# Layer norm in eight groups measured one ahead, router product with tokens on the output partitions, one addition moved, and one head loop for three engines

## The chip, the cores and the metric

The kernel runs on one core of one Trainium2 chip. A core has five instruction streams that run beside one another and meet only at semaphores: TensorE (PE in the profile, its weight loads PEld), VectorE (DVE), ScalarE (ACT), GpSimd (POOL) and SyncE (SP). SyncE issues most DMAs; GpSimd issues the indirect ones. The metric is the device time of one execution, in microseconds (us).

## What is computed

A parallel block: the input is normalised once, and both an attention layer and a mixture-of-experts layer work on the result; both are added to the input. There are 4096 tokens (2 batches of 2048) of width 256, 16 heads of 64, and 32 experts of which each token takes 8.

```python
xn = (x - mean(x)) / sqrt(var(x) + 1e-5)                  # per token

Q, K, V = xn @ W_Q + b_Q, xn @ W_K + b_K, xn @ W_V + b_V  # per head
attn = softmax(Q @ K.T / 8) @ V @ W_O + b_O               # summed over heads

scores = sigmoid(xn @ router_weight.T)                    # 4096 x 32
idx = top_k(scores + e_score_correction_bias, 8)
w = scores[idx] / sum(scores[idx]) * 2.5
# each expert keeps its first 512 tokens
routed = sum over the token's experts of w * down(silu(min(g, 7)) * clip(u, -7, 7))
shared = (silu(xn @ shared_gate.T) * (xn @ shared_up.T)) @ shared_down.T

out = x + attn + routed + shared
```

All arithmetic is in 32-bit floats, up to queries and keys, which are kept as a rounded high part and a low part.

## The kernel before

Three functions follow one another: `project_and_route`, `run_experts` and `attend`. Each writes one instruction stream per engine by hand, and the order of the lines in a stream is the order in which that engine works. A wait holds back everything behind it in the same stream.

`project_and_route` works on tiles of 128 tokens (NT = 32 of them) and on chunks of 512 tokens (NC = 8 chunks of TPC = 4 tiles).

The norm (L346 to L361): SyncE loads x in four DMAs of eight tiles. VectorE takes each group in turn: `bn_stats` per tile (L349), `bn_aggr` per tile (L353), a wait for GpSimd, which adds epsilon and takes the power -1/2 (L265, L268), and then one `tensor_scalar` per tile (L358) that makes `xn`. At the end of each chunk it raises `xn_done`.

The router (L475 to L509): for each chunk TensorE transposes `xn` (eight 128 by 128 transposes, L498), ScalarE copies them out to `xnT` (L311), and TensorE multiplies with the router weights as stationary operand (L478): 32 output partitions, one per expert, and 512 columns, one per token. ScalarE takes the sigmoid into `score_T` (L305). TensorE turns the scores back with four small transposes a chunk (L486, `turn_scores`), two chunks later. When all are turned, ScalarE copies them to `score` (L317) and raises `score_done`. TensorE starts on queries and keys after that.

The routing (L372 to L432): VectorE adds the output bias `bo` to all of x (L374, one instruction of 8192 elements per partition), which the shared expert adds in much later (L444). Then come the bias on the scores (L378), top 8, the counts per expert, and the table `index` of slots (`index_done`), and then the gains (L429 to L432, eight rounds of three instructions).

Queries and keys (L523 to L534): a chunk has 16 units of 128 rows. TensorE makes a unit in one of four PSUM banks (L528). ScalarE writes the high part (L325, one of four buffers, free when the unit four before has been stored) and a full copy (L329, one of two buffers). GpSimd subtracts the two into the low part (L274), and SyncE stores both (L211). The first three chunks (ROUTED = 3) run like this, unrolled, while VectorE does the routing; between them SyncE writes zeros into the expert buffer (L199). After them GpSimd scatters the tokens to their experts (L289), 256 indirect DMAs, and the other engines work on the shared expert (L337, L439, L444, L539, L554, in a loop over the chunks, each chunk stored from one buffer, L221), on the other five chunks and on V. The loads for the first experts wait for the end of the scatter.

`attend` works through 32 heads, 16 of each batch, with 16 slots each. `slots(b, h)` lists what each slot does; work that lags (the product with V, the output projection) belongs to the head before. Scores (L1110), their maximum (L1239), the exponential (L1193) and a block transpose (L1256) follow one another per tile; SyncE exchanges the blocks of a group of four tiles by twelve DMAs (L934). TensorE runs `over_heads`: for each batch the first head unrolled, a loop over pairs of heads for 1 to 14, and the last head unrolled. ScalarE, VectorE and GpSimd run `over_single_heads`, the same with one head per turn:

```python
for b in range(B):
    for s in slots(b, 0): body(b, 0, s)
    with nc.Fori(1, H - 1, engines=[eng.engine], hint_back_edge=True) as h:
        for s in slots(b, (h,)): body(b, (h,), s)
    for s in slots(b, H - 1): body(b, H - 1, s)
```

So heads 0, 15, 16 and 31 are written out and heads 1 to 14 and 17 to 30 are loops, on every engine. At the change of batch (head 16) SyncE stores the accumulator `acc` of the first batch and loads that of the second (`renew`), and GpSimd waits for those loads.

## Time and profile before

| | us |
|---|---|
| median of three timed runs | 3158.5 |
| lowest and highest | 3153.64, 3159.38 |
| the profiled execution, first to last instruction (span) | 3342.4 |
| norm, router, and routing until the scatter's first copy | 0 to 146.0 |
| scatter's indirect DMAs | 147.5 to 513.3 |
| first expert loads issued | 717.5 |
| first attention scores | 964.9 |
| one attention head in a loop | 72.6 |

The profile is of one execution, the only time of which is its span. Rows of a timeline give the start, the duration, the engine, the line of the kernel, the operation, what it writes and reads, how often it comes in a row, and in brackets how long the engine stood idle before it and what ended that. "issue" there means that it waited for nothing that the profile shows. "SPq" rows are DMAs being issued by SyncE, not their landing.

### The profile page before, as it was taken

How to read it: one execution, taken by the hardware profiler on the slowest of the kernel's cores; microseconds unless marked ns; L12 is line 12 of the kernel's file. 1: busy time of each engine (PE TensorE's matmuls, PEld its weight loads, DVE VectorE, ACT ScalarE, POOL GpSimd, SP SyncE). 2: the span in 40 equal slices, each digit the busy share in tenths (PEclk: the TensorE clock that was granted, in tenths of full speed). 3: DMA queues.
4: the chain of work that ended last, by engine and by line, in shares of the span. 5: the costliest groups of instructions: out<-in, count | busy, mean ns of one | idle time of the engine just before them, and what ended most of it. 6: DMA issues, size and time to landing. Idle time of an engine off the chain costs nothing.

```text
span 3342.4 us, 53910 instructions
## 1 busy us (share of the span) xinstructions
PE 3124.5 (93%) x13443; PEld 1609.9 (48%) x13444; DVE 2625.2 (79%) x2773; ACT 1965.3 (59%) x3797; POOL 2101.7 (63%) x2148
## 2 busy tenths in 40 slices
PE   7965659999979999999999999999999999999998
PEld 3433323445544555555555555455555555555554
DVE  8600013433359999999999999999999999999995
ACT  4500003203447777777777777677777777777775
POOL 4877771001126777777777777667777777777776
PEclk9987769999989999999999999999999999999999
DMA  8810017776658988879899888898888889888987
GB/s 315 326 66 23 17 42 283 252 178 209 229 155 227 227 226 215 220 202 222 225 223 225 215 217 204 210 253 221 225 220 217 214 209 221 225 223 218 219 204 182
DMA packets 318996, 685.52 MB, mean 205 GB/s; under 512 B 120749, under 2 KB 170680, under 8 KB 318544
## 3 DMA queue, kind: packets, MB, share of 16 engines
q1 hardware_dynamic: 289744, 626.48, 71.1%
q0 software_dynamic: 29184, 58.22, 5.4%
q8 instruction: 32, 0.52, 0.1%
q14 instruction: 36, 0.29, 0.0%
HBM read 198.37 MB, written 159.51 MB: 107 GB/s over the span
## 4 chain that ended last, share of the span: by engine, by line
PE 64%; DMA 2%; SPq 1%; DVE 1%; issue 1%; POOL 1%; ACT 0%; POOLq 0%; ACTq 0%
PE at_ps L1110 26%; PE at_ps L1142 25%; PE at_ps L1157 8%; PE at_ps L1123 5%; DMA at_moved<-at_blocks 1%; SPq L934 1%; DVE at_half_max L1239 1%; DVE at_blocks L1256 1%; DMA out<-ahead_acc 0%; POOL at_moved L1052 0%; POOL ahead_acc L1067 0%; ACT at_prob L1193 0%; DMA ahead_acc<-base 0%; SPq L783 0%; POOL ahead_acc L1044 0%
## 5 line engine op out<-in xcount | busy, mean ns | idle before, releaser
L1193 ACT ACTIVATE at_prob<-at_ps,at_neg_max 128x1024 f32<-128x1024 f32 x1024 | 1150.4, 1123 | 323.7 <-DVE at_neg_max L1244 284.5
L1239 DVE TENSOR_REDUCE at_half_max<-at_ps 128x1 f32<-128x1024 f32 x1024 | 1202.2, 1215 | 26.6 <-PE at_ps L1110 25.2
L1256 DVE STREAM_TRANSPOSE at_blocks<-at_prob 128x1792 f32<-128x1792 f32 x512 | 1043.1, 2037 | 5.9 <-DMA at_moved<-at_blocks 3.2
L1052 POOL COPY at_moved<-at_blocks 32x1792 f32<-32x1792 f32 x512 | 858.2, 1676 | 159.2 <-DVE at_blocks L1256 61.0
L1110 PE MATMUL at_ps<-ahead_k_hl,ahead_q_hh 128*128 128x512 f32 x2048 | 854.1, 417 | 22.9 <-ACT at_prob L1193 16.2
L1142 PE MATMUL at_ps<-at_moved,at_v 128*64 128x512 f32 x3584 | 863.2, 595 | 6.9 <-DMA at_moved<-at_blocks 6.9
L1110 PE MATMUL at_ps<-ahead_k_hl,ahead_q_ll 128*128 128x512 f32 x2048 | 809.4, 395 | 0.0
L1067 POOL TENSOR_TENSOR ahead_acc<-ahead_acc,at_scaled 128x256 f32<-128x256 f32 x512 | 376.5, 735 | 228.0 <-ACT at_scaled L1205 105.6
L1110 PEld LDWEIGHTS at_ps<-ahead_k_hl,ahead_q_hh 128*128 128x128 f32 x2048 | 388.6, 190 | 96.9 <-ACT at_prob L1193 24.2
L1142 PEld LDWEIGHTS at_ps<-at_moved,at_v 128*64 128x64 f32 x3584 | 262.5, 138 | 354.5 <-issue 299.6
L1205 ACT ACTIVATE at_scaled<-at_ps,at_inv 128x256 f32<-128x256 f32 x512 | 242.9, 474 | 316.2 <-PE at_ps L1157 263.0
L1110 PEld LDWEIGHTS at_ps<-ahead_k_hl,ahead_q_ll 128*128 128x128 f32 x2048 | 389.3, 190 | 68.1
L1157 PE MATMUL at_ps<-ahead_dn,ahead_xe 128*64 128x256 f32 x2048 | 334.6, 405 | 3.7 <-ACT at_scaled L1205 2.4
L289 POOL DMA_INDIRECT xbuf<-pr_ebase,pr_stage_i x256 | 249.9, 976 | 100.2 <-issue 73.8
L1123 PEld LDWEIGHTS at_ps<-keep_ident,at_prob 128*128 128x128 f32 x1024 | 104.3, 141 | 413.7 <-issue 364.9
L648 POOL DMA_DIRECT2D ye<-ahead_acc x32 | 24.3, 758 | 424.2 <-ACT ahead_acc L665 421.0
L1123 PE MATMUL at_ps<-keep_ident,at_prob 128*128 128x128 f32 x1024 | 225.2, 302 | 1.2 <-ACT at_scaled L1205 1.2
L1193 ACT ACTIVATION_READ_ACCUMULATOR at_prob<-at_ps,at_neg_max 128x1 f32 x1024 | 204.8, 200 | 0.0
L1157 PEld LDWEIGHTS at_ps<-ahead_dn,ahead_xe 128*64 128x64 f32 x2048 | 102.7, 135 | 189.7 <-issue 185.5
L337 ACT ACTIVATE pr_score<-pr_ps 128x512 f32<-128x512 f32 x32 | 19.1, 597 | 296.3 <-remote 239.4
L1181 ACT COPY at_turned_sb<-at_ps 128x256 f32<-128x256 f32 x512 | 186.7, 365 | 9.1 <-PE at_ps L1123 9.1
L539 PE MATMUL pr_ps<-pr_xnT,pr_wg 128*128 (+1 forms) x128 | 79.9, 749 | 110.1 <-DVE pr_tables L439 72.8
(112 smaller groups left out, 2783.7 us busy)
## 6 DMA issues: line engine op xcount, KB each, us to landing
at_moved<-at_blocks SPq DMA_DIRECT2D x1536, 224.0 KB
ahead_k_hl<-k_parts SPq DMA_DIRECT2D x64, 512.0 KB, 8.2
ahead_q_hh<-q_parts SPq DMA_DIRECT2D x128, 256.0 KB, 4.3
ahead_q_ll<-q_parts SPq DMA_DIRECT2D x128, 256.0 KB, 6.1
xbuf<-pr_zeros SPq DMA_DIRECT2D x32, 512.0 KB, 3.9
q_parts<-pr_part_hi SPq DMA_DIRECT2D x64, 256.0 KB
q_parts<-pr_part_lo SPq DMA_DIRECT2D x64, 256.0 KB
k_parts<-pr_part_hi SPq DMA_DIRECT2D x64, 256.0 KB
```

Of the source, the lines that this page charges most:

```text
L289: nc.gpsimd.indirect_dma_start(out=scr["xbuf"][:, :], out_offset=bass.IndirectOffsetOnAxis(ap=stage_i[:, q, k:k + 1], axis=0), in_=stage_x ...
L1052: nc.gpsimd.tensor_copy(moved[r * 32:(r + 1) * 32, parity, r, :, :, :], blocks[r * 32:(r + 1) * 32, parity, r, :, :, :]).then_inc(diag_don ...
L1067: nc.gpsimd.tensor_tensor(acc[:, t, :], acc[:, t, :], scaled_sb[:, t % RING, :], ALU.add).then_inc(added, 1)
L1110: last = nc.tensor.matmul(ps[:, bank, :], q[:, g % 2, j * P:(j + 1) * P], k_hl[:, side, c * CH:(c + 1) * CH], start=first, stop=not first)
L1123: last = nc.tensor.transpose(ps[:, TURN_BANK, j * P:(j + 1) * P], prob[:, s["s"] % 2, t * P:(t + 1) * P], keep["ident"][:, :])
L1142: last = nc.tensor.matmul(ps[side:side + DH, PV_BANK, :], v[:, t, :], p_T, start=(place == 0 and n < 2), stop=(place == GT - 1 and n >= le ...
L1157: last = nc.tensor.matmul(ps[side:side + DH, TURN_BANK, 0:D], oT[:, g % 2, j * P + side:j * P + side + DH], wo[:, s["out_side"], :], start ...
L1181: nc.scalar.copy(turned_sb[:, parity, :, :, j, :], ps[:, TURN_BANK, 0:TURNED * P].rearrange("p (t r c) -> p t r c", r=QD, c=32)).then_inc( ...
L1193: nc.scalar.activation(prob[:, i % 2, half * 1024:(half + 1) * 1024], ps[:, banks[0]:banks[1], :].rearrange("p b c -> p (b c)"), ACT.Exp, ...
L1205: nc.scalar.activation(scaled_sb[:, t % RING, :], ps[:, TURN_BANK, 0:D], ACT.Identity, scale=inv[:, t:t + 1]).then_inc(scaled, 1)
L1239: nc.vector.tensor_reduce(half_max[:, i % 2, half:half + 1], ps[:, banks[0]:banks[1], :], AX.XY, ALU.max).then_inc(max_step, 1)
L1256: nc.vector.transpose(blocks[:, parity, :, j, :, :].rearrange("p c t k -> p t c k"), prob[:, (s["s"] - 1) % 2, 0:MOVED * P].rearrange("p ( ...
```

## The change

x is loaded in eight DMAs of four tiles. The norm runs in eight groups, one a chunk, and VectorE measures group c before it normalises group c - 1. The router product has the transposed tokens as stationary operand and the router weights (32 columns) as moving operand, one product per tile and half of the width, so the scores come out with tokens on the partitions; the sigmoid writes them straight to `score`. The turned scores, their copy and the semaphores for both are gone. TensorE waits for the seventh sigmoid ahead of the queries and for the eighth ahead of the fourth unit, which takes the last bank. VectorE's addition of `bo` stands behind the index. In attention TensorE, ScalarE and VectorE run heads 1 to 30 of both batches in one loop (TensorE two heads per turn, the other two one). GpSimd keeps `over_single_heads`, and SyncE's stream isn't touched there.

```diff
-            for g in range(4):
-                sp.dma_start(x_sb[:, g * XG:(g + 1) * XG, :],
...
+            for c in range(NC):
+                sp.dma_start(x_sb[:, c * TPC:(c + 1) * TPC, :],
+                             io["x"][c * CH:(c + 1) * CH, :].rearrange("(t p) d -> p t d", p=P)
+                             ).then_inc(x_loaded[c], 16)
...
-            for g in range(4):
-                tiles = slice(g * XG, (g + 1) * XG)
-                wait_apart(pool, moments_done, g + 1, pool_waits)
+            for c in range(NC):
+                tiles = slice(c * TPC, (c + 1) * TPC)
+                wait_apart(pool, moments_done, c + 1, pool_waits)
...
             def sigmoid(c):
                 act.wait_ge(logits_done, c + 1)
-                wait_pos(act, scores_turned, c - 1)
-                nc.scalar.activation(score_T[:, c % 2, :], ps[0:E, 6 + c % 2, :], ACT.Sigmoid
+                nc.scalar.activation(score[:, c * TPC:(c + 1) * TPC, :],
+                                     ps[:, 6 + c % 2, 0:TPC * E].rearrange("p (t e) -> p t e", e=E), ACT.Sigmoid
                                      ).then_inc(sigmoid_done, 1)
...
-            for half in range(2):
-                act.wait_ge(scores_turned, (half + 1) * NC // 2)
-                nc.scalar.copy(score[:, half * 16:half * 16 + 16, :],
-                               ps[:, 4 + half, :].rearrange("p (t e) -> p t e", e=E)).then_inc(score_done, 1)
...
+            def measure(c):
+                dve.wait_ge(x_loaded[c], 16)
+                tiles = range(c * TPC, (c + 1) * TPC)
                 for t in tiles:
                     last = nc.vector.bn_stats(stats[:, t, :], x_sb[:, t, :])
                 last.then_inc(stats_done, 1)
-                dve.wait_ge(stats_done, g + 1)
+                dve.wait_ge(stats_done, c + 1)
                 for t in tiles:
                     last = nc.vector.bn_aggr(moments[:, t, :], stats[:, t, :])
                 last.then_inc(moments_done, 1)
-                dve.wait_ge(moments_done, g + 1)
-                dve.wait_ge(rstd_done, g + 1)
-                for t in tiles:
+
+            def normalise(c):
+                dve.wait_ge(moments_done, c + 1)
+                dve.wait_ge(rstd_done, c + 1)
+                for t in range(c * TPC, (c + 1) * TPC):
                     last = nc.vector.tensor_scalar(xn[:, t, :], x_sb[:, t, :], moments[:, t, 0:1],
                                                    rstd[:, t:t + 1], ALU.subtract, ALU.mult)
...
+            measure(0)
+            for c in range(1, NC):
+                measure(c)
+                normalise(c - 1)
+            normalise(NC - 1)
...
-            link(nc.vector.tensor_tensor(x_sb[:, :, :], x_sb[:, :, :],
-                                         bo[:, :].unsqueeze(1).to_broadcast([P, NT, D]), ALU.add))
-
-            dve.wait_ge(score_done, 2)
+            dve.wait_ge(sigmoid_done, NC)
             link(nc.vector.tensor_tensor(key[:, :, :], score[:, :, :],
...
             dve.wait_ge(index_done, 1)
 
+            link(nc.vector.tensor_tensor(x_sb[:, :, :], x_sb[:, :, :],
+                                         bo[:, :].unsqueeze(1).to_broadcast([P, NT, D]), ALU.add))
             for k in range(K):
...
-                for k in range(DK):
-                    last = nc.tensor.matmul(ps[0:E, 6 + c % 2, :], wr[:, k, :], xnT[:, k, c * CH:(c + 1) * CH],
-                                            start=(k == 0), stop=(k == DK - 1))
+                for j in range(TPC):
+                    t = c * TPC + j
+                    for k in range(DK):
+                        last = nc.tensor.matmul(ps[:, 6 + c % 2, j * E:(j + 1) * E], xnT[:, k, t * P:(t + 1) * P],
+                                                wr[:, k, :], start=(k == 0), stop=(k == DK - 1))
                 last.then_inc(logits_done, 1)
-
-            def turn_scores(c):
...
-            pe.wait_ge(score_done, 2)
+            pe.wait_ge(sigmoid_done, NC - 1)
             def qk(c):
                 for n, u, is_key, pair in qk_units(c):
                     w = wk if is_key else wq
+                    if isinstance(c, int) and n == 3:
+                        pe.wait_ge(sigmoid_done, NC)
...
         def over_heads(eng, body):
...
+            for s in slots(0, 0):
+                body(0, 0, s)
+            with nc.Fori(0, B * H // 2 - 1, engines=[eng.engine], hint_back_edge=True) as i:
+                for u in (1, 2):
+                    for s in slots(0, (i, u)):
+                        body(0, (i, u), s)
+            for s in slots(B - 1, H - 1):
+                body(B - 1, H - 1, s)
+
+        def over_each_head(eng, body):
+            for s in slots(0, 0):
+                body(0, 0, s)
+            with nc.Fori(1, B * H - 1, engines=[eng.engine], hint_back_edge=True) as h:
+                for s in slots(0, (h,)):
+                    body(0, (h,), s)
+            for s in slots(B - 1, H - 1):
+                body(B - 1, H - 1, s)
...
-            over_single_heads(act, body)
+            over_each_head(act, body)
...
-            over_single_heads(dve, body)
+            over_each_head(dve, body)
```

## Rows read from the trace of the kernel before

**Rows 1.** The page: the chain that ended last, shares of the span by engine.

```profile
PE 64%; DMA 2%; SPq 1%; DVE 1%; issue 1%; POOL 1%; ACT 0%; POOLq 0%; ACTq 0%
```

**Rows 2.** Windows: us, busy time (instructions) of each engine, granted clock, DMA share, GB/s.

```profile
100.00:120.00 20.00, 18.92 (x43) 7.36 (x42) 19.73 (x12) 12.79 (x21) 18.32 (x11) 1.00 1.02 390
```

**Rows 3.** Timeline, first group of the norm: start us, us, engine, line, operation.

```profile
6.97 2.71 DVE L349 BATCH_NORM_STATS2 pr_stats<-pr_x 128x6 f32<-128x256 f32 x8 [4.83 <-DMA pr_x<-in_x]
9.71 0.64 DVE L353 BATCH_NORM_AGGREGATE pr_moments<-pr_stats 128x2 f32<-128x6 f32 x8
...
10.79 1.68 POOL L268 TENSOR_TENSOR pr_rstd<-pr_veps,pr_minus_half 128x8 f32<-128x8 f32 x1
...
12.59 2.67 DVE L358 TENSOR_SCALAR pr_xn<-pr_x,pr_moments,pr_rstd 128x256 f32<-128x256 f32 x8 [2.24 <-POOL pr_rstd L268]
```

**Rows 4.** Timeline, TensorE in the norm and router stage.

```profile
14.12 3.64 PE L498 MATMUL pr_ps<-keep_ident,pr_xn 128*128 128x128 f32 x16 [14.12 <-DVE pr_xn L358]
...
22.18 0.86 PEld L498 LDWEIGHTS pr_ps<-keep_ident,pr_xn 128*128 128x128 f32 x8 [2.60 <-DVE pr_xn L358]
...
23.20 1.90 PE L478 MATMUL pr_ps<-pr_xnT,pr_wr 128*32 128x512 f32 x4
...
25.04 0.43 PE L486 MATMUL pr_ps<-keep_ident,ahead_xe 32*128 32x32 f32 x4
```

**Rows 5.** Timeline, end of the norm and first query product.

```profile
37.05 2.68 DVE L358 TENSOR_SCALAR pr_xn<-pr_x,pr_moments,pr_rstd 128x256 f32<-128x256 f32 x8 [2.17 <-POOL pr_rstd L268]
...
39.76 8.69 DVE L374 TENSOR_TENSOR pr_x<-pr_x,pr_bo 128x8192 f32<-128x8192 f32 x1
...
48.70 1.95 PE L528 MATMUL pr_ps<-pr_xnT,pr_wq 128*128 128x512 f32 x4 [0.77 <-ACT pr_score L317]
```

**Rows 6.** DMA queues, first 60 us: GB/s in 40 slices of 1.5 us.

```profile
GB/s 0 78 300 352 371 355 347 349 348 373 421 426 421 421 404 407 415 363 398 414 423 415 421 423 412 426 412 113 11 0 0 0 0 0 0 0 339 291 406 377
```

**Rows 7.** Timeline, GpSimd's subtractions beside VectorE, alone and together.

```profile
52.03 1.27 POOL L274 TENSOR_TENSOR pr_part_lo<-ahead_xe,pr_part_hi 128x512 fp32r<-128x512 f32 x1 [15.10 <-ACT ahead_xe L329]
...
95.43 5.17 POOL L274 TENSOR_TENSOR pr_part_lo<-ahead_xe,pr_part_hi 128x512 fp32r<-128x512 f32 x3 [1.28 <-ACT ahead_xe L329]
...
96.06 2.17 DVE L431 TENSOR_TENSOR pr_tables<-pr_tables,pr_weight 128x1024 f32<-128x1024 f32 x1
```

**Rows 8.** Timeline, ScalarE's copies of two units, steady part.

```profile
121.76 0.69 ACT L325 ACTIVATE pr_part_hi<-pr_ps,pr_bq 128x512 fp32r<-128x512 f32 x1 [1.42 <-DMA q_parts<-pr_part_lo]
...
125.84 0.69 ACT L325 ACTIVATE pr_part_hi<-pr_ps,pr_bq 128x512 fp32r<-128x512 f32 x1 [1.44 <-DMA q_parts<-pr_part_lo]
```

**Rows 9.** Waits from 140 to 520 us: who for whom, total, times, longest us.

```profile
DVE pr_key L444 <- remote: 146.6, 6, 37.3
```

**Rows 10.** Timeline, VectorE's first shared-expert product.

```profile
146.69 0.69 DVE L439 TENSOR_TENSOR pr_tables<-pr_score,pr_ps 128x512 f32<-128x512 f32 x1 [10.79 <-ACT pr_score L337]
```

**Rows 11.** Windows from head to head (13 to 17), columns as in rows 2.

```profile
1910.86:1983.44 72.58, 72.58 (x355) 37.76 (x353) 71.87 (x69) 53.76 (x109) 53.82 (x55) 1.00 0.87 223
1983.44:2057.34 73.90, 72.79 (x355) 37.64 (x353) 71.97 (x69) 53.87 (x109) 53.91 (x55) 1.00 0.85 208
2057.34:2136.37 79.03, 75.47 (x354) 38.83 (x353) 72.01 (x69) 53.68 (x109) 57.01 (x58) 0.96 0.86 212
2136.37:2209.89 73.52, 72.97 (x355) 37.85 (x354) 71.68 (x69) 53.55 (x109) 53.22 (x54) 1.00 0.86 237
2209.89:2287.13 77.24, 74.52 (x355) 38.12 (x354) 72.09 (x69) 54.02 (x109) 52.19 (x54) 0.98 0.92 232
```

**Rows 12.** Timeline, stalls in heads 15 to 17, and instruction DMA (2100 to 2125).

```profile
2115.25 1.11 ACT L1193 ACTIVATE at_prob<-at_ps,at_neg_max 128x1024 f32<-128x1024 f32 x1 [4.48 <-issue]
...
2116.51 0.80 PE L1110 MATMUL at_ps<-ahead_k_hl,ahead_q_hh 128*128 128x512 f32 x1 [3.56 <-ACT at_prob L1193]
...
2238.48 1.98 PE L1142 MATMUL at_ps<-at_moved,at_v 128*64 128x512 f32 x4 [2.35 <-DMA at_moved<-at_blocks]
...
q8 instruction: 1, 0.02, 0.3%
```

More of the change, by code:

```diff
@@ L167, in project_and_route @@
         block = stack.enter_context(nc.Block())
-        XG = NT // 4
         ZR = SLOTS // P // 4
@@ L344, in _ @@
             nc.vector.memset(zeros, 0.0).then_inc(zero_made, 1)
-            for g in range(4):
-                tiles = range(g * XG, (g + 1) * XG)
-                dve.wait_ge(x_loaded[g], 16)
+            def measure(c):
+                dve.wait_ge(x_loaded[c], 16)
+                tiles = range(c * TPC, (c + 1) * TPC)
                 for t in tiles:
@@ L476, in logits @@
                 wait_pos(pe, sigmoid_done, c - 1)
-                for k in range(DK):
-                    last = nc.tensor.matmul(ps[0:E, 6 + c % 2, :], wr[:, k, :], xnT[:, k, c * CH:(c + 1) * CH],
-                                            start=(k == 0), stop=(k == DK - 1))
-                last.then_inc(logits_done, 1)
-            def turn_scores(c):
-                pe.wait_ge(sigmoid_done, c + 1)
-                for t in range(c * TPC, (c + 1) * TPC):
-                    last = nc.tensor.transpose(ps[:, 4 + t // 16, (t % 16) * E:(t % 16 + 1) * E],
-                                               score_T[:, c % 2, t % TPC * P:(t % TPC + 1) * P],
-                                               keep["ident"][0:E, 0:E])
-                last.then_inc(scores_turned, 1)
+                for j in range(TPC):
[3 more added lines that the diff above has]
+                                                wr[:, k, :], start=(k == 0), stop=(k == DK - 1))
+                last.then_inc(logits_done, 1)
             pe.wait_ge(consts_made, 1)
@@ L880, in over_heads @@
         def over_heads(eng, body):
-            for b in range(B):
-                for s in slots(b, 0):
-                    body(b, 0, s)
-                with nc.Fori(0, H // 2 - 1, engines=[eng.engine], hint_back_edge=True) as i:
-                    for u in (1, 2):
-                        for s in slots(b, (i, u)):
-                            body(b, (i, u), s)
-                for s in slots(b, H - 1):
-                    body(b, H - 1, s)
+            for s in slots(0, 0):
[14 more added lines that the diff above has]
+                body(B - 1, H - 1, s)
         def over_single_heads(eng, body):
```

16 lines of the change are left out of this document (3 added, 13 removed).

## The prediction

> **What bounds the kernel now.** I read the page first. TensorE holds 64% of the chain that ended last, no other name over 2% [rows 1], so a stage counts only by the time at which it lets TensorE go on. The change touches two places, so the next views are timelines of the first 150 us and windows from head to head.
>
> The norm runs in four groups of eight token tiles. In each, VectorE takes 2.71 us of statistics and 0.64 us of aggregation, then waits 2.24 us for GpSimd's 1/sqrt (1.68 us of it is the power), then normalises for 2.67 us [rows 3]. The fourth normalisation ends at 39.7 us, and the first query product starts at 48.7 us [rows 5]; between them lie the last transposes, router products, turned scores and copies. The routing addition L374 (8.69 us) runs just there, beside an idle GpSimd [rows 5].
>
> From there to 146 us the three first query/key chunks are produced, 48 units of 2.04 us (two units lie 4.08 us apart, and ScalarE waits each time for a store to land [rows 8]). The DMA engines are full at 390 GB/s [rows 2]. So this stage is bound by its stores, and it ends earlier only as far as its stores start earlier. They have room: DMA traffic stops at about 42 us and resumes at about 54 us [rows 6]. What follows (the scatter, the shared expert, the other chunks, V) starts when this stage ends and moves with it.
>
> The attention heads take 72.58 us each while all engines are in their loops, TensorE busy throughout (head 13 in [rows 11]). Heads 14 to 17 take 73.90, 79.03, 73.52 and 77.24 us [rows 11]. That is 13.4 us over four normal heads. In head 15 ScalarE stands for 4.48 us with nothing to wait for, a block of instruction DMA falls into that time, and TensorE waits 3.56 us for it; its clock is granted at 0.96 over that head, part of it at the lower of its two levels, 1.2 GHz [rows 11, 12]. In head 17 TensorE waits 2.35 us for a block exchange [rows 12], a DMA that SyncE issues late behind the stores and loads of the accumulator.
>
> **The execution.** The profiled span is 3342.4 us and has no other time beside it; the three timed runs have a median of 3158.5 us, 183.9 us less. The shared-expert stage has such an amount of waiting in it: VectorE alone waits 146.6 us there, six times, for its base store [rows 9], ScalarE as well. I take it that the timed runs lack most of that. Neither edited place lies in it, so I apply the differences to 3158.5 us in whole microseconds.
>
> **Norm, part by part.** x arrives in eight pieces. The first megabyte was there at 6.97 us [rows 3], and at some 350 GB/s [rows 6] half of it is there 1.5 us earlier, at 5.5 us. Measuring one group ahead lets GpSimd's 2.24 us run beside VectorE work: from the second group on, a group's normalisation and the next measurement (1.3 + 1.7 us, halves of rows 3) lie between. Only the first and the last normalisation can wait, at most 0.5 and 0.9 us. VectorE's work is 4 x (2.71 + 0.64 + 2.67) = 24.1 us, and twice as many groups add some 0.8 us of pipeline ends. So the norm ends at 5.5 + 24.1 + 0.8 + 0.9 = 31.3 us.
>
> **Router product.** Before, a chunk costs TensorE 1.90 us of products and 0.43 us of turning scores [rows 4]. Now the tokens are the weights: eight products a chunk, each split in two as the 1.90 us row shows (4 instructions for 2 products), so 16 loads of 128 columns with 32 moving columns behind each. No row shows this form. Its nearest row is the transposes' load, 0.86 us for eight, 0.108 us each [rows 4]; 16 give 1.72 us, with ends 1.8 us. The upper end is the pace of the first sixteen transposes, 3.64 us [rows 4], so 3.6 us a chunk. I take 1.8 us, since after the first pieces the transposes go at the faster pace. TensorE then needs 1.09 + 1.8 = 2.9 us a chunk against VectorE's 3.0, so it hardly falls behind; but its first pieces are slow. From 10.9 us it does three groups of transposes and one router product by some 20 us, and 5 x 1.09 + 7 x 1.8 = 18.1 us are left. The first query product starts at about 38.3 us instead of 48.7: 10.4 us earlier, rounded to 10.5. The score copies of ScalarE and the turned scores are gone from that path. The empty DMA stretch caps this gain at 12 us; at 3.6 us a chunk it is lost (third rival). The waits on the sigmoid ahead of units 0 and 3 cost nothing: the seventh sigmoid is over while the last router product runs.
>
> **The moved addition.** It isn't free where it goes. Behind the index, VectorE runs it while GpSimd subtracts the low parts. Three such subtractions in a row, 1.27 us each alone, take 5.17 us beside VectorE's two-input additions and products, one of which takes 2.17 us [rows 7]. Each waits for the other for up to a whole instruction. For 8.69 us of one instruction GpSimd then stands still, and behind its subtraction wait SyncE's stores of that unit, TensorE's bank and ScalarE's buffer. The stores in flight cover at most four units, 4 x 2.04 = 8.2 us, so the stage loses between 0.5 and 8.7 us. About half of the four have landed at any time, which leaves some 3.2 us of cover: 5.5 us lost. VectorE's own lateness is hidden: its first shared-expert product came after 10.79 us of idle time [rows 10], and VectorE's routing, too, starts some 10 us earlier.
>
> The Trainium skill says of this ("SBUF — State Buffer", section Who interferes with whom) that a VectorE instruction with two SBUF inputs and a GpSimd instruction that reads SBUF exclude each other for the whole instruction. The rows agree; by a plain sharing of bandwidth the loss would be near the lower bound.
>
> **Heads.** TensorE, ScalarE and VectorE now stay in one loop from head 1 to 30, so they fetch no new code in heads 15 to 17. This removes head 15's excess of 6.45 us and about half of head 16's 0.94: 7 us. GpSimd and SyncE still leave their loops and still renew the accumulator, so heads 14 and 17 keep their 1.3 and 4.7 us. The bounds are 3.6 us (the wait alone) and 13.4 us (everything). Two more loop turns cost nothing: a looped head takes 72.58 us with its turn.
>
> **Sum.** -10.5 + 5.5 - 7.0 = -12.0 us, so 3158.5 - 12 = 3146.5 us.
>
> **The rivals.**
> First, the addition doesn't hold the stores up, because enough of them are in flight (the lower bound): -10.5 + 0.5 - 7 = -17, 3141.5 us. For it: four buffers; against it: ScalarE waits for a landing at each second unit [rows 8].
> Second, the norm gains nothing because GpSimd's 1/sqrt now runs beside VectorE and shuts it out as in rows 7, 1.94 us a group. The norm ends at 46.8, the query product starts at 51.8 us, 3.1 us later: +3.1 + 5.5 - 7 = +1.6, 3160.1 us. Against it: the instructions that were shut out in rows 7 read two tiles; normalising reads one, and its 256 elements take as long as their statistics, 0.33 us [rows 3]. The Trainium skill ("VectorE: DVE Perf Modes", section Mode 2×_2P) lets a float32 tensor_scalar between SBUF tiles take both ports, and by that this rival would hold.
> Third, TensorE bounds the norm at 3.6 us of router product a chunk: the product starts at 10.9 + 8 x 4.7 + 3.6 = 52 us, some 3 us later, 3160 us; at half that excess 3155 us.
> Fourth, the change doesn't do what it says in the heads: code for SyncE and GpSimd is what holds them up. Then -10.5 + 5.5 = -5, 3153.5 us.
> Fifth, slower: the shared expert's single base buffer gets caught behind the scatter in timed runs as it does in the profile. One such wait was up to 37.3 us [rows 9]; -12 + 37 = +25, 3183.5 us. It decides as soon as one more of the eight stores is caught. Against it: scatter and shared expert move together.
>
> **How the numbers follow.** Chances: forecast 0.50 (alone 3141 to 3152), first 0.20, second 0.08, third 0.09, fourth 0.08, fifth 0.05. The range 3135 to 3157 takes in the forecast, the first, the fourth and half of the third, and leaves out under 0.2. A measurement of this kernel can tell about 0.2%, 6.3 us, from no change. Faster by more: nearly all of the forecast and the first, 0.70; within: 0.24; slower: 0.06.
>
> **What would show it.** In the profile of the changed kernel: VectorE without idle time between groups until about 31 us; 16 loads a chunk at about 0.11 us; the first query product near 38 us; one subtraction of some 10 us beside the moved addition and a hole of some 5 us in the DMA rate there; the scatter's first copy near 141 instead of 146 us; heads 15 and 16 at 72.6 us, 14 and 17 unchanged. I am wrong if normalising rows lengthen beside GpSimd, if loads take 0.2 us, if no subtraction is stretched, or if head 15 keeps its wait.

## The result

Beside each other, 14 runs each, the kernel before takes 3158.56 us (3153.64 to 3161.64) and the changed one 3164.68 us (3160.72 to 3168.58): a ratio of 1.0021, 95% interval 1.0014 to 1.0028. The change costs 6.1 us; the forecast was 12 us less than before. The profiled execution of the changed kernel has a span of 3159.9 us and a time of 3161.59 us, so 1.7 us lie around the span. Its line numbers are four to eleven lower than those of before in the norm and routing and three lower in the heads; only the router product has the same one. L352 normalises, L489 transposes, L478 multiplies with the router weights, L517 the query and key products, L317 the high part, L270 GpSimd's subtraction, L424 the moved addition, L279 the scatter's first copy.

VectorE's side of the norm came as forecast. Timeline of the changed kernel, VectorE's and GpSimd's second group and VectorE's last normalisation, to set beside [rows 3]:

```profile
6.76 1.37 DVE L341 BATCH_NORM_STATS2 pr_stats<-pr_x 128x6 f32<-128x256 f32 x4
8.17 0.38 DVE L345 BATCH_NORM_AGGREGATE pr_moments<-pr_stats 128x2 f32<-128x6 f32 x4
8.46 1.35 DVE L352 TENSOR_SCALAR pr_xn<-pr_x,pr_moments,pr_rstd 128x256 f32<-128x256 f32 x4
...
9.01 1.05 POOL L264 TENSOR_TENSOR pr_rstd<-pr_veps,pr_minus_half 128x4 f32<-128x4 f32 x1
...
28.13 1.38 DVE L352 TENSOR_SCALAR pr_xn<-pr_x,pr_moments,pr_rstd 128x256 f32<-128x256 f32 x4 [0.35 <-POOL pr_rstd L264]
```

No row waits for GpSimd but the last, for 0.35 us, and the norm ends at 29.5 us. Normalising beside GpSimd's power (8.46 and 9.01) takes 1.35 us, and 1.38 us at the end of the norm with GpSimd idle: it isn't held up.

TensorE is what failed. Timeline of the changed kernel, TensorE, an early chunk and the end of the stage, to set beside [rows 4, 5]:

```profile
12.96 1.94 PE L489 MATMUL pr_ps<-keep_ident,pr_xn 128*128 128x128 f32 x8 [1.05 <-DVE pr_xn L352]
14.69 3.46 PE L478 MATMUL pr_ps<-pr_wr,pr_xnT 128*128 128x32 f32 x16
...
43.03 1.95 PE L489 MATMUL pr_ps<-keep_ident,pr_xn 128*128 128x128 f32 x8
44.77 6.88 PE L478 MATMUL pr_ps<-pr_wr,pr_xnT 128*128 128x32 f32 x32
51.46 3.45 PE L517 MATMUL pr_ps<-pr_xnT,pr_wq 128*128 128x512 f32 x4
54.75 1.88 PE L517 MATMUL pr_ps<-pr_xnT,pr_wk 128*128 128x512 f32 x4
```

In the kernel before, the first router product and the transposes that follow it:

```profile
17.69 2.83 PE L478 MATMUL pr_ps<-pr_xnT,pr_wr 128*32 128x512 f32 x4
...
22.18 1.09 PE L498 MATMUL pr_ps<-keep_ident,pr_xn 128*128 128x128 f32 x8 [1.65 <-DVE pr_xn L358]
```

Eight transposes take 1.95 us from the first chunk to the last, where before they fell to 1.09 us after the first chunks; sixteen router products take 3.46 us. That is about half pace, and it ends only during the first products of 512 columns (3.45 us, then 1.88). The windows show that TensorE did not rest (columns as in [rows 2], the engines in the order PE, PEld, DVE, ACT, POOL):

```profile
20.00:30.00 10.00, 10.00 (x49) 10.00 (x50) 9.06 (x37) 2.87 (x7) 4.02 (x6) 1.00 1.03 403
30.00:40.00 10.00, 10.00 (x49) 10.00 (x50) 0.00 (x0) 2.87 (x6) 0.00 (x0) 1.00 1.02 417
40.00:50.00 10.00, 10.00 (x50) 10.00 (x49) 0.00 (x0) 2.31 (x5) 0.00 (x0) 1.00 0.12 47
```

It works without a pause, VectorE idles from 29.5 us on, and from 42 us the DMA engines do too. The clock column says 1.00 here only because the trace holds no clock event ahead of 54.5 us, where the upper level begins; the durations tell the level.

Then the moved addition. Timeline, VectorE, GpSimd and TensorE's next product, and windows of four microseconds around it:

```profile
99.16 8.69 DVE L424 TENSOR_TENSOR pr_x<-pr_x,pr_bo 128x8192 f32<-128x8192 f32 x1
...
99.92 9.06 POOL L270 TENSOR_TENSOR pr_part_lo<-ahead_xe,pr_part_hi 128x512 fp32r<-128x512 f32 x1 [1.40 <-ACT ahead_xe L321]
...
109.03 3.69 PE L517 MATMUL pr_ps<-pr_xnT,pr_wq 128*128 128x512 f32 x4 [8.02 <-POOL pr_part_lo L270]
```

```profile
100.00:104.00 4.00, 1.00 (x3) 0.17 (x1) 4.00 (x1) 1.84 (x3) 4.00 (x1) 1.00 1.01 389
104.00:108.00 4.00, 0.00 (x0) 0.00 (x0) 3.97 (x2) 0.00 (x0) 4.00 (x1) 0.71 0.05 17
108.00:112.00 4.00, 2.97 (x4) 1.42 (x5) 3.97 (x2) 1.95 (x3) 4.00 (x3) 0.50 0.35 131
112.00:116.00 4.00, 4.00 (x10) 1.62 (x10) 3.93 (x4) 2.63 (x4) 4.00 (x3) 0.94 1.01 386
```

One subtraction of 1.27 us takes 9.06 us, the stores run dry (17 GB/s), TensorE waits 8.02 us for it, and its clock falls to the lower level (0.50).

### The profile page after: what moved, and what is told of

It reads as the page before. It is cut to its first block, busy times and chain, and to the rows that moved or that the text cites. A ratio compares the mean times of both kernels' runs of the same rounds, so it can differ in the third digit from the quotient of the medians.

```text
span 3159.9 us, 54293 instructions
## 1 busy us (share of the span) xinstructions
PE 3088.0 (98%) x13507; PEld 1622.0 (51%) x13508; DVE 2628.2 (83%) x2773; ACT 1961.1 (62%) x3795; POOL 2111.9 (67%) x2156
## 4 chain that ended last, share of the span: by engine, by line
PE 70%; DVE 1%; DMA 1%; SPq 1%; issue 0%; ACT 0%; POOL 0%; DVEq 0%; ACTq 0%; POOLq 0%
PE at_ps L1107 28%; PE at_ps L1139 27%; PE at_ps L1154 9%; PE at_ps L1120 6%; SPq L931 1%; DMA at_moved<-at_blocks 1%; DVE at_half_max L1236 1%; DVE at_blocks L1253 1%; DMA out<-ahead_acc 0%; ACT at_scaled L1202 0%; SPq L772 0%; DVE at_neg_max L1241 0%; ACT at_prob L1190 0%; POOL ahead_acc L1064 0%; SPq L779 0%
## 5 line engine op out<-in xcount | busy, mean ns | idle before, releaser
L1236 DVE TENSOR_REDUCE at_half_max<-at_ps 128x1 f32<-128x1024 f32 x1024 | 1201.8, 1214 | 18.0 <-PE at_ps L1107 16.9
L1029 POOL DMA_INDIRECT ahead_gu<-ye,at_g_index x128 | 132.4, 1034 | 77.6 <-POOL at_g_gain L1025 28.2
L1029 POOL DMA_INDIRECT ahead_xe<-ye,at_g_index x128 | 131.0, 1023 | 58.8 <-issue 29.9
```

Of the source, the lines that this page charges most:

```text
L1029: nc.gpsimd.indirect_dma_start(out=row(k), out_offset=None, in_=scr["ye"][:, :], in_offset=bass.IndirectOffsetOnAxis(ap=g_index[:, k:k + 1 ...
L1236: nc.vector.tensor_reduce(half_max[:, i % 2, half:half + 1], ps[:, banks[0]:banks[1], :], AX.XY, ALU.max).then_inc(max_step, 1)
```

## The experiments

Where a median stands without a ratio of its own beside it, its runs of the kernel before on the same chip are at 3157.10 us (first four experiments), 3157.66 us (next four) or 3156.52 us (last four). "First high part" is ScalarE's first L317 (L325 before). Medians of kernels that were measured apart are also compared by their ratios to the kernel before, since its own median moves by up to 2 us.

The expectations name runs by labels: a2_heads is "The heads alone", a3_add_back "The addition at its old place", a4_old_router "The old router form", b1_add_back_old_router "Both undone", b3_warm_add_back "TensorE brought to the upper level first", b4_warm_kept "The upper level kept with one product a chunk", and d2_kept_again is b4_warm_kept once more.

### The kernel before, once more

> The kernel before, profiled once more, since its first profiled execution has a span of 3342.4 us, 184 us over its timed runs. Theory: what was too long lies in the shared expert between 141 and 481 us alone; a span near 3157 us, the first query product at 48.7 us, the scatter's first copy at 146.0 us, the heads again 2377.5 us with heads 14 to 17 at 73.9, 79.0, 73.5 and 77.2 us. In the changed kernel the scatter's first copy came at 157.3 us, 11.3 us later, and the heads took 2367.8 us, 9.7 us less: +1.6 us, while the medians differ by 6.1 us. This profile is to show in which stage the other 4.5 us lie. Rival: heads 15 to 17 of the first profile were disturbed as its shared expert was; then the heads take about 2368 us here and the change gained nothing in them.

Time 3154.3 us, span 3152.7 us. Timeline, ScalarE's first high part and GpSimd's first copy of the scatter; then the changed kernel's same two:

```profile
50.86 0.69 ACT L325 ACTIVATE pr_part_hi<-pr_ps,pr_bq 128x512 fp32r<-128x512 f32 x1 [2.14 <-PE pr_ps L528]
...
146.12 0.19 POOL L283 COPY pr_stage_i<-keep_index 128x8 uint32<-128x8 uint32 x1
```

```profile
54.95 0.69 ACT L317 ACTIVATE pr_part_hi<-pr_ps,pr_bq 128x512 fp32r<-128x512 f32 x1 [2.99 <-PE pr_ps L517]
...
157.31 0.19 POOL L279 COPY pr_stage_i<-keep_index 128x8 uint32<-128x8 uint32 x1
```

The surplus of the first profile was mostly in the shared expert: its last base is made at 311.4 us here, at 482.8 us there, 171.4 of the 189.7 us between the spans. Another 14.6 us lie between there and the heads and 3.7 us in the heads. The heads begin at 778.9 us here and at 792.1 us in the changed kernel. The difference can now be laid out against the forecast, this execution against the changed one:

| | before | changed | difference | forecast |
|---|---|---|---|---|
| first high part (norm, router) | 50.9 | 55.0 | +4.1 | -10.5 |
| from there to the scatter's first copy | 95.3 | 102.4 | +7.1 | +5.5 |
| from there to the first attention scores | 632.8 | 634.8 | +2.0 | 0 |
| the heads to the end | 2373.8 | 2367.8 | -6.0 | -7.0 |
| sum | 3152.7 | 3159.9 | +7.2 | -12.0 |

Three quarters of the miss are the first line: 14.6 of 19.2 us. The third line isn't a cost of the change that any row shows: it lies between 632.8 and 635.7 us in all profiles below, with and without each part. The rival is refuted for head 15 (78.91 us here again), but the theory missed too: the heads take 2373.8 us, between its 2377.5 and the rival's 2368, with head 14 at 72.62 and head 17 at 75.64 us.

### The heads alone

> The kernel before with the change of the heads alone: TensorE, ScalarE and VectorE in one loop over heads 1 to 30. Theory: the heads go from 2377.5 to 2367.8 us as in the two profiles, so 3158.6 - 9.7 = 3148.9 us, a ratio of 0.997; head 15 at 72.6 us. Rival (the long heads of the first profile were a disturbance of that execution): 3158.6 us, a ratio of 1.000.

```diff
 # the kernel before, with over_heads and over_each_head of the changed kernel
-            over_single_heads(act, body)
+            over_each_head(act, body)
...
-            over_single_heads(dve, body)
+            over_each_head(dve, body)
```

3155.93 us, ratio 0.9997 (0.9988 to 1.0006): no gain that can be measured. Windows of heads 15, 17 and 31 (the last with the end of the kernel), first of the kernel before, then of this one:

```profile
1870.01:1948.92 78.91, 75.42 (x354) 38.83 (x353) 72.01 (x69) 53.62 (x109) 57.61 (x58) 0.96 0.85 213
...
2022.44:2098.08 75.64, 73.02 (x355) 37.54 (x354) 72.12 (x69) 53.97 (x109) 49.76 (x52) 1.00 0.94 241
3043.98:3152.68 108.70, 96.52 (x484) 48.04 (x483) 75.62 (x73) 63.71 (x131) 76.43 (x80) 0.99 0.73 182
```

```profile
1870.36:1942.93 72.57, 72.57 (x355) 37.76 (x354) 71.86 (x69) 53.70 (x109) 57.75 (x58) 1.00 0.89 222
...
2015.80:2093.22 77.42, 74.72 (x354) 38.47 (x353) 72.31 (x69) 54.07 (x109) 51.77 (x54) 0.98 0.93 232
3036.73:3150.64 113.91, 98.31 (x484) 48.48 (x483) 75.74 (x73) 63.94 (x131) 76.39 (x80) 0.97 0.68 172
```

Head 15 gives 6.3 us, as forecast, and head 31 takes 5.2 us of it back, head 17 1.8 us. In head 31 ScalarE stood 2.03 us with nothing to wait for in the kernel before, earlier in the head's work; now it stands as it stood in head 15 of [rows 12], 53.4 us into the head both times:

```profile
3094.63 1.11 ACT L1201 ACTIVATE at_prob<-at_ps,at_neg_max 128x1024 f32<-128x1024 f32 x1 [4.47 <-issue]
...
3095.89 0.49 PE L1118 MATMUL at_ps<-ahead_k_hl,ahead_q_hh 128*128 128x512 f32 x1 [3.54 <-ACT at_prob L1201]
```

### The addition at its old place

> The changed kernel with one part undone: the addition of the output bias stands again ahead of the routing, where VectorE waits for the sigmoids in any case. Theory (the 8.69 us addition stopped GpSimd's subtractions, and the DMA engines moved nothing for some 5 us): the routed stage gets 7.0 us shorter, the changed kernel's 11.3 us of lateness at the scatter minus the 4.3 us by which its first bias copy already was late; 3164.7 - 7.0 = 3157.7 us; no window of 100:115 with under 380 GB/s; first query product still at 51.5 us. Rival (TensorE's late start alone makes the time, the stall is caught up later): 3164 to 3165 us.

```diff
             dve.wait_ge(weights_loaded, N_WEIGHTS * 16)
+            link(nc.vector.tensor_tensor(x_sb[:, :, :], x_sb[:, :, :],
+                                         bo[:, :].unsqueeze(1).to_broadcast([P, NT, D]), ALU.add))
             dve.wait_ge(sigmoid_done, NC)
...
-            link(nc.vector.tensor_tensor(x_sb[:, :, :], x_sb[:, :, :],
-                                         bo[:, :].unsqueeze(1).to_broadcast([P, NT, D]), ALU.add))
             for k in range(K):
```

3158.95 us, ratio to before 1.0004 (0.9995 to 1.0014), so 5.7 us under the changed kernel's 3164.68 (5.4 us by the ratios). The addition runs from 30.4 to 39.1 us, in VectorE's idle time. Windows at the place where it had been:

```profile
100.00:104.00 4.00, 3.33 (x8) 1.25 (x7) 3.90 (x4) 2.63 (x5) 2.99 (x2) 1.00 1.03 393
104.00:108.00 4.00, 3.38 (x8) 1.14 (x7) 3.97 (x3) 2.60 (x5) 3.96 (x3) 1.00 1.02 389
```

The hole is gone; from the first high part (55.53 us, the first query product at 51.73) to the scatter's first copy (152.14) it is 96.6 us instead of 102.4. The rival falls: 5.8 us of the 7.1 are the addition.

### The old router form

> The changed kernel with another part undone: the router product again with experts on the output partitions, its scores turned by TensorE; norm in eight groups, the late addition and the heads stay. Theory (the form with tokens as weights holds TensorE at half its pace, 1.95 us for eight transposes and 3.46 us for sixteen router products): with 512-column products the pace doubles within the first chunks as before, 1.09 + 1.90 + 0.43 = 3.4 us a chunk; the norm ends at 29.5 us on VectorE, the first query product starts at about 41 us instead of 51.5, and the time falls by some 10 us to 3154 us. Rival (the norm in eight groups, not the form of the router product, keeps TensorE slow): transposes stay at 1.95 us for eight, the first query product comes after 50 us and the time stays at 3163 to 3165 us.

```diff
-                for j in range(TPC):
-                    t = c * TPC + j
-                    for k in range(DK):
-                        last = nc.tensor.matmul(ps[:, 6 + c % 2, j * E:(j + 1) * E], xnT[:, k, t * P:(t + 1) * P],
-                                                wr[:, k, :], start=(k == 0), stop=(k == DK - 1))
+                for k in range(DK):
+                    last = nc.tensor.matmul(ps[0:E, 6 + c % 2, :], wr[:, k, :], xnT[:, k, c * CH:(c + 1) * CH],
+                                            start=(k == 0), stop=(k == DK - 1))
...
 # with turn_scores, score_T, ScalarE's two copies and their semaphores as before
```

3154.63 us, 10 us under the changed kernel (8.5 us by the ratios), ratio to before 0.9994 (0.9985 to 1.0003). Timeline of TensorE:

```profile
13.03 1.94 PE L503 MATMUL pr_ps<-keep_ident,pr_xn 128*128 128x128 f32 x8 [1.05 <-DVE pr_xn L359]
14.90 3.03 PE L483 MATMUL pr_ps<-pr_xnT,pr_wr 128*32 128x512 f32 x4
17.86 1.09 PE L503 MATMUL pr_ps<-keep_ident,pr_xn 128*128 128x128 f32 x8
18.89 1.90 PE L483 MATMUL pr_ps<-pr_xnT,pr_wr 128*32 128x512 f32 x4
...
40.96 1.95 PE L533 MATMUL pr_ps<-pr_xnT,pr_wq 128*128 128x512 f32 x4 [0.77 <-ACT pr_score L316]
```

The pace doubles during the first router product of 512 columns, and the first query product comes at 41.0 us, as expected. The rival falls: the norm in eight groups doesn't keep TensorE slow. The addition still costs: from the first high part (42.96) to the scatter (144.90) it is 101.9 us.

### Both undone

> The changed kernel with the router product in its old form and the addition at its old place; the norm in eight groups and the heads stay. Theory (each of the two parts costs what its own run showed, and they add): the first query product at 41 us and the first bias copy at 43 us as in a4_old_router, 7.9 us ahead of the kernel before, and 95 us from there to the scatter's first copy as in the kernel before, so the scatter near 138 us; 3157.1 - 7.9 - 1.2 (the heads alone) = 3148 us. Rival (the earlier start is eaten by the stores or by a late routing, since a4_old_router gained only 2.5 us on the kernel before): scatter at 144 to 146 us, 3154 to 3156 us.

```diff
-            link(nc.vector.tensor_tensor(x_sb[:, :, :], x_sb[:, :, :], ...   # behind the index
+            link(nc.vector.tensor_tensor(x_sb[:, :, :], x_sb[:, :, :], ...   # ahead of the routing
...
-                        last = nc.tensor.matmul(ps[:, 6 + c % 2, j * E:(j + 1) * E], xnT[:, k, t * P:(t + 1) * P],
+                    last = nc.tensor.matmul(ps[0:E, 6 + c % 2, :], wr[:, k, :], xnT[:, k, c * CH:(c + 1) * CH],
```

These are the edits of the last two experiments together: 3146.49 us, ratio 0.9963 (0.9950 to 0.9977). First query product 41.71 us, first high part 43.71, scatter 138.94: 95.2 us between them, as in the kernel before. In the rows the two parts add up. In the times they make 13.9 us by the ratios where this kernel is 18.3 us under the changed one, with an interval of some 4 us to either side; what the rest is isn't shown.

### TensorE brought to the upper level first

> The changed kernel with the addition at its old place, and with eight products of 512 columns of zeros on TensorE ahead of the norm, while it waits for x (their result is used by nothing). Compared with a3_add_back it differs in these products alone. Theory (the new router form is slow because TensorE comes to it at the lower of its two clock levels, 1.2 GHz, and does nothing that raises it): the granted clock rises during the zeros, transposes take 1.09 us for eight and router products 1.7 to 1.8 us a chunk, the first query product comes at about 38 us instead of 51.7, the time is 3159 - 13 = 3146 us. Rival (transposes and products of 32 columns don't hold the upper level either): the rows fall back to 1.95 and 3.46 us soon after the zeros, the first query product comes at 50 us or later, 3158 to 3160 us.

```diff
+            def keep_busy(n):
+                for _ in range(n):
+                    nc.tensor.matmul(ps[:, 5, :], zeros[:, 0:P], zeros[:, 0:CH], start=True, stop=True)
+
+            pe.wait_ge(zero_made, 1)
+            keep_busy(8)
             pe.wait_ge(consts_made, 1)
             for c in range(NC):
 # and the addition at its old place
```

3143.88 us, ratio 0.9957 (0.9943 to 0.9971). Timeline of TensorE:

```profile
2.18 9.62 PE L484 MATMUL pr_ps<-pr_zeros 128*128 128x512 f32 x16 [2.18 <-DVE pr_zeros L336]
11.64 1.04 PE L495 MATMUL pr_ps<-keep_ident,pr_xn 128*128 128x128 f32 x8
...
18.76 1.09 PE L495 MATMUL pr_ps<-keep_ident,pr_xn 128*128 128x128 f32 x8 [0.20 <-DVE pr_xn L352]
19.69 1.87 PE L478 MATMUL pr_ps<-pr_wr,pr_xnT 128*128 128x32 f32 x16
...
35.04 3.40 PE L523 MATMUL pr_ps<-pr_xnT,pr_wq 128*128 128x512 f32 x4
38.27 1.88 PE L523 MATMUL pr_ps<-pr_xnT,pr_wk 128*128 128x512 f32 x4
```

This decides it. The same instructions that took 1.95 and 3.46 us in the run with the addition at its old place, too, take 1.09 and 1.87 us, with nothing changed but eight products on zeros (16 instructions) ahead of them; now TensorE waits for the norm (0.20 us), as the forecast had it, and the first query product comes at 35.0 us. One thing wasn't expected: a dip to the lower level at 34.5 us, at the end of the last router products, which makes the first query product take 3.40 us. The windows' clock shows it:

```profile
30.00:34.00 4.00, 4.00 (x38) 4.00 (x38) 3.70 (x1) 1.63 (x4) 0.00 (x0) 1.00 1.01 414
34.00:38.00 4.00, 4.00 (x13) 2.45 (x13) 4.00 (x1) 0.28 (x1) 0.00 (x0) 0.57 1.03 418
38.00:42.00 4.00, 4.00 (x10) 1.75 (x10) 3.93 (x21) 2.62 (x5) 2.05 (x2) 1.00 0.84 334
```

So the rival falls for the 22 us that this stage lasts; that this work would hold the upper level for longer is not shown.

### The upper level kept with one product a chunk

> As b3_warm_add_back, with one more product of 512 columns of zeros behind the transposes of each chunk. Theory of the clock: 1.09 + 0.95 + 1.75 = 3.8 us a chunk at the upper level throughout, the first query product at about 42 us, 3149 us: slower than b3_warm_add_back if that holds its level by itself, faster if it falls back. Rival (the loads of 128 columns for 32 moving columns have a price of 0.21 us each at any clock): 1.09 + 0.95 + 3.46 = 5.5 us a chunk, first query product after 54 us, 3162 us.

```diff
 # as the last, in the loop over the chunks, behind the transposes
                 if c == 0:
                     pe.wait_ge(wr_loaded, 16)
+                keep_busy(1)
                 if c:
                     logits(c - 1)
```

3140.73 us, ratio 0.9942 (0.9928 to 0.9955), the fastest version here: 16.9 us under the kernel before. Router products take 1.87 us throughout, the first query product comes at 39.65 us. The fixed-price rival falls, and the theory's 3149 us missed by 8 us. It beats the last kernel by 3.2 us though it starts queries 4.6 us later; both were measured again below.

### ScalarE's code shifted

> As b1_add_back_old_router, with waits that are long met added to ScalarE behind its query/key copies, where it idles: 248 instructions of 64 bytes, so that its code in the heads stands 512 bytes ahead of where it stands in the kernel before, modulo 16 KB, as it does in the changed kernel (ScalarE's program there is 512 bytes shorter). Theory (ScalarE's stall of 4.4 us in the last head comes from where its code lies: 53.4 us into head 15 in the kernel before, 53.4 us into head 31 in a2_heads and a4_old_router, nowhere in the changed kernel and a3_add_back): b1_add_back_old_router has the stall in head 31, this one has none, and is 2 to 6 us faster. Rival (chance or the order of the front decides): both have it or neither, and the same time.

```diff
 # as "both undone", in ScalarE's stream behind its last query/key copies
+            for _ in range(496):
+                act.wait_ge(consts_made, 1)
```

The 496 waits are 248 instructions in the trace. 3143.97 us, ratio 0.9949 (0.9935 to 0.9963), against 0.9963 (0.9950 to 0.9977) without it: the intervals overlap, and in the profiles its first query product already came 1.3 us earlier, so the times don't decide. The theory's premise doesn't hold: ScalarE stands in head 31 of the changed kernel too, and with the addition put back (2.44 us). Timeline of ScalarE in head 31 of the changed kernel, of the kernel with both undone, and of this one:

```profile
3107.22 0.47 ACT L1202 ACTIVATE at_scaled<-at_ps,at_inv 128x256 f32<-128x256 f32 x1 [2.36 <-issue]
```

```profile
3086.51 1.11 ACT L1206 ACTIVATE at_prob<-at_ps,at_neg_max 128x1024 f32<-128x1024 f32 x1 [2.89 <-DVE at_blocks L1269]
```

```profile
3090.87 0.47 ACT L1220 ACTIVATE at_scaled<-at_ps,at_inv 128x256 f32<-128x256 f32 x1 [2.01 <-POOL ahead_acc L1082]
```

The last two name another engine, but in the traces the wait instruction ahead of each is itself late by 2.81 and 1.95 us, with nothing to wait for. So the shift doesn't remove the stall; it moves it to the operation at which the changed kernel has it. Counted along all of ScalarE's instructions in the traces, waits included, the stall of head 31 comes after 7,107 of them in all nine profiles with the new heads and no shift, and after 7,363, 256 more, with the shift, whose stream is 249 longer; so it stands seven instructions further on in the work. With the old heads the stalls of heads 15 and 31 come after 3,827 and 7,004 in all four profiles. So the place of the stall goes with the place in ScalarE's program, as the theory has it. Its length doesn't, and that the changed kernel's place is free of a stall has fallen. Why ScalarE stands there no run shows.

### The heads twice more, and the two warm kernels again

> b4_warm_kept with the heads as in the kernel before (two loops, left after head 14 and again after head 30). Theory (the change of the heads is worth the 1.2 us that a2_heads measured, since ScalarE's stall only moves from head 15 to the last head): 3140.7 + 1.2 = 3142 us, and head 15 is long again, at 78 to 79 us, with head 31 shorter than in b4_warm_kept by some 3 us. Rival (the change is worth the 5 to 7 us that the heads show in the profiles, 2373.8 before against 2367.8 to 2368.7 us): 3146 to 3148 us.

```diff
 # one product a chunk, with over_heads of the kernel before
-            over_each_head(act, body)
+            over_single_heads(act, body)
...
-            over_each_head(dve, body)
+            over_single_heads(dve, body)
```

> The kernel of b4_warm_kept again, to stand beside the others of this call: 3140.7 us, first query product at 39.7 us.

> The kernel before with the norm in eight groups measured one ahead, and nothing else. Theory (the norm alone brings the first query product from 48.9 to 41 us, and the start passes whole to the end): 3157.7 - 7.9 = 3149.8 us, scatter's first copy at 138 us. With a2_heads' 1.2 us this gives 3148.6 us for both, where b1_add_back_old_router had 3146.5. Rival (the heads are worth 5 to 7 us): 3152 to 3153 us, as b1_add_back_old_router has the heads too.

```diff
 # the kernel before, with x in eight DMAs and GpSimd's loop over eight groups
-            for g in range(4):
-                tiles = range(g * XG, (g + 1) * XG)
...
+            measure(0)
+            for c in range(1, NC):
+                measure(c)
+                normalise(c - 1)
+            normalise(NC - 1)
```

> The kernel of b3_warm_add_back again, since its first query product came 4.6 us ahead of b4_warm_kept's and its median was 3.2 us behind. Theory (the lead of the start passes to the end, and the heads of single executions differ by 4 us): 4 to 5 us under d2_kept_again, 3136 to 3138 us. Rival (something behind the start eats the lead): 3141 to 3144 us, and the rows show where.

They give 3153.72, 3140.74, 3151.12 and 3142.82 us (the last with runs from 3136.99 to 3159.61); ratios to before 0.9992 (0.9983 to 1.0000), 0.9947 (0.9934 to 0.9960), 0.9980 (0.9971 to 0.9989) and 0.9968 (0.9953 to 0.9982).

The norm alone gains 5.4 us, where 7.9 was expected: the first query product at 41.76 us, 7.1 us ahead of before. For the heads there are now three pairs that differ in them alone (head times from the profiles, without and with the change). The second pair ran on two chips, so each of its kernels is taken against its own kernel before; its medians alone differ by 4.6 us.

| pair | time | all heads | head 15 | head 17 | head 31 |
|---|---|---|---|---|---|
| before, heads alone | -1.2 | -2.6 | 78.91 to 72.57 | 75.64 to 77.42 | 108.70 to 113.91 |
| norm alone, both undone | -5.8 | -7.0 | 78.17 to 72.57 | 77.03 to 75.54 | 112.72 to 113.46 |
| one product a chunk, old and new heads | -13.0 | -12.0 | 78.45 to 72.57 | 75.71 to 73.79 | 116.72 to 112.72 |

So both expectations for the old heads missed: neither 1.2 nor 5 to 7 us, but 13. Head 15 gives 5.6 to 6.3 us in every pair. Heads 17 and 31 add or take up to 5 us, by the program; one and the same program, the kernel before, has 111.54 and 108.70 us for head 31 in its two profiles, so part of that is the execution. With the old heads ScalarE stalls twice, 6.14 us in head 15 and 5.04 us in head 31 of the third pair (4.41 and 2.03 us in the kernel before); with the new heads it stalls in head 31 alone (3.04 us). So the stall doesn't simply move from one to the other. Timeline of ScalarE in the third pair's kernel with the old heads:

```profile
1926.97 0.47 ACT L1201 ACTIVATE at_scaled<-at_ps,at_inv 128x256 f32<-128x256 f32 x1 [6.14 <-issue]
...
3092.63 0.20 ACT L1189 ACTIVATION_READ_ACCUMULATOR at_prob<-at_ps,at_neg_max 128x1 f32 x1 [5.04 <-issue]
```

The two warm kernels repeat: 35.13 against 39.30 us for the first query product, heads beginning at 766.9 and 770.2 us, and the median still 2.1 us the other way, because the heads take 2373.4 against 2368.4 us; head 17 (76.49 against 73.79) and head 31 (117.31 against 112.72) are more than that. So the theory missed: the lead is lost, not in the stage behind the norm but in those two heads. What makes them long in one program and short in another stays open.

## Why the prediction was wrong

**What failed** is one sentence of the router's part: "I take 1.8 us, since after the first pieces the transposes go at the faster pace." In the kernel before they do, but what lies ahead of the faster pace there is the router product of 512 columns (2.83 us in the row at 17.69 us, then 1.90), and that is the work that the change removes. The row was read as a property of time passed; it was a result of the work around it. What the runs showed in its place: TensorE stays at half pace through the whole stage, 3.46 us of router products and 1.95 us of transposes a chunk, and eight products on zeros ahead of it are enough to bring 1.87 and 1.09 us. The third rival had TensorE as the limit and the price, 3.6 us a chunk (3.46 measured); it got a chance of 0.09. Its first query product at 52 us (51.5 measured) is near in part by luck: it counts the transposes at 1.09 us and nine router products where there are eight. It gave 3160 us where 3164.68 were measured; against the table above it is short by 1.1 us at the start, 1.6 us in the addition's stage, the 2.0 us that no row explains, and 1.0 us of the heads.

The term's size: forecast -10.5 us, measured +4.1 at the first high part. In the kernel with zeros the forecast's own reasoning comes out: 1.87 us a chunk (1.8), TensorE waiting for the norm, first query product at 35.0 us (38.3; the two parts given for it, 20 and 18.1, make 38.1).

The Trainium skill ("TensorE: Matmul & The Clock Gate", Part 1: The HAM clock gate) says that sustained work lifts TensorE from 1.2 to 2.4 GHz. The trace agrees for the products of 512 columns and not for this stage: TensorE was busy in every microsecond from 15 to 51 us and stayed at half pace.

**The norm** was right: forecast 31.3 us for its end, measured 29.5; no wait but the last, 0.35 us. The second rival (GpSimd shutting the normalisation out) fell with the 1.35 us rows: four tiles take as long beside GpSimd's power as with GpSimd idle. That normalising takes both ports, on which the rival leaned, did not show.

**The moved addition** was right in mechanism: one subtraction took 9.06 us, where about 10 was forecast. GpSimd stood still, as the Trainium skill has it ("SBUF — State Buffer", Who interferes with whom): a VectorE instruction with two SBUF inputs contends with a GpSimd instruction that reads SBUF, under an exclusive lock. The trace agrees with 9.06 us beside 8.69. The size came out as well: forecast +5.5 (0.5 to 8.7); the addition put back gives 5.8 us in the stage and 5.4 to 5.7 us in the time, and 6.7 us in the stage with the old router form (101.9 against 95.2). Part of that is luck. The 5.5 us rest on 3.2 us of cover, where half of the four stores would be 4.1 us, and on no term for the clock: the stall also sends TensorE to the lower level, so that the next product takes 3.69 us instead of 1.88. The first rival, that the stores in flight cover it, fell.

**The heads**: forecast -7.0 (3.6 to 13.4), in the two profiles -6.0, and the three pairs give -1.2, -5.8 and -13.0 us in the time. The term for head 15 (6.45) was right each time. Wrong was "heads 14 and 17 keep their 1.3 and 4.7 us", as if these were constants, and that the last head had no place in the sum: it is written out too, ScalarE stalls in it in every profile, and it varies by up to 8.6 us between them. The fourth rival fell with head 15 at 72.57 us. The fifth did not occur: no base store was caught in the changed kernel's profile.

**Costed at nothing and right**: the waits on the seventh and eighth sigmoid, and the loop turns (72.57 us a head). Costed at nothing and not shown either way: the stages between scatter and heads, 2.0 us longer in this pair of profiles.

## What to carry over

Ask of every duration what the engine did just before it, and whether the change removes that: a form that keeps TensorE busy with weight loads and 32 columns ran at half pace for 36 us here, and sixteen instructions on zeros ahead of it brought it to the full one. Before moving a long two-input VectorE instruction, look for the stretch where GpSimd stands idle; the same 8.69 us cost nothing at 30 us and some 5.7 us at 99 us. A stall in code that is written out behind a loop is no constant: price it at every exit, the last one too, and keep a range for what the other edits do to it.

## What the runs showed of the hardware

- TensorE stayed at the lower of its clock levels (1.2 GHz) while transposing and multiplying with 32 columns without a pause from 15 to 51 us (1.95 us for eight transposes, 1.09 at the upper level), and rose during the first products of 512 columns. After products of zeros it kept the upper level through the same work from 11.6 to 34 us. Whether it is the transposes, the loads or the few columns that don't raise it is not separated.
- It fell once more at the end of that work, at 34.5 and 35.7 us in the two runs of the kernel without products in between (granted clock 0.57 and 0.71 in the window 34 to 38 us). With one product of 512 columns a chunk the first query product took 3.30 us in one profile and 1.96 us in the other, so the fall came in one of two.
- A column of granted clock reads 1.00 where the trace has no clock event yet (the first is at 54.5 us in the changed kernel), while rows of known kind take nearly twice their time.
- ScalarE's stalls with nothing to wait for, in the heads that are written out, came at the same count of ScalarE's instructions in every profile with the same loops (7,107 with the new heads) and moved on by 256 when 248 instructions of waits were put ahead of them. Their length ran from 1.9 to 6.1 us by the program; with one and the same stream on ScalarE it was 2.36 us in the changed kernel and 2.75 to 3.04 us in those with zeros on TensorE.
